# The setup of a gated cross-attention block: the context's own layer norm, and another order of the products

## The chip, the cores and the metric

The kernel runs on one core of one Trainium2 chip. A core has TensorE (PE in the profile; its weight loads are PEld), VectorE (DVE), ScalarE (ACT), GpSimd (POOL) and SyncE (SP), which only issues transfers here. Each works through its own list of instructions in order; semaphores hold an instruction until another engine has done its part. The metric is the time of one execution on the device in microseconds, as the median of several runs.

## The reference, cut to what matters

A block of a Flamingo-like network: gated cross-attention of x (2 x 1024 x 256) to a context (2 x 77 x 256), then a gated FFN with a top-k mask.

```python
def _L0_xattn_ref(x, context, Wq, Wkv, Wo, null_kv, q_scale, k_scale, ...):
    xn = layer_norm(x, ln_in_g, ln_in_b)          # x itself is layer-normed before the call
    cn = layer_norm(context, ln_ctx_g, ln_ctx_b)
    q = xn @ Wq
    k, v = jnp.split(cn @ Wkv, 2, axis=-1)
    q, k, v = (split_heads(q), split_heads(k), split_heads(v))   # 16 heads of 64
    k = jnp.concatenate([k, nk], axis=2)          # a null key and value: 78 keys
    v = jnp.concatenate([v, nv], axis=2)
    q = l2_normalize(q) * q_scale
    k = l2_normalize(k) * k_scale
    attn = jax.nn.softmax(jnp.einsum('bhid,bhkd->bhik', q, k) * 8.0, axis=-1)
    out = jnp.einsum('bhik,bhkd->bhid', attn, v)
    out = out.transpose(0, 2, 1, 3).reshape(B, N, INNER) @ Wo
    return layer_norm(out, ln_out_g, ln_out_b)
x = x + tanh(g_xattn[0]) * _L0_xattn_ref(_layernorm(x), ctx_1024, ...)
x = x + tanh(g_ffn[0]) * _L0_ffn_ref(_layernorm(x), Wm, Wp, Wc1, Wc2)
```

## The kernel before, in words

The 2,048 rows of x are 16 tiles of 128 rows, eight for each of the two batches; two tiles together are a chunk (there are eight), whose rows are turned on TensorE into columns. Numbers that need more than one pass are split into a high and a low part (`Ah` and `Al`, `VWh` and `VWl`, `xnh` and `xnl`, `Wqh` and `Wql`), and `three` multiplies high by high, low by high and high by low (lines 1335 to 1337).

The kernel has a setup and then a loop over the tiles. The setup makes four things.

- The context: its layer norm (`first_norm` on VectorE, together with that of the first four tiles of x), its scaled copy `cz`, the turn on TensorE (line 1399), the copy `cT` with gain and bias, and then keys and values as products with `Wkv_s` (lines 1408 and 1422).
- The keys folded into the query weights: `wq_times_keys`, twelve steps n = 0 to 11 (line 1453). ScalarE takes each from PSUM as the high part (`a_high`), VectorE makes the low part (`a_low`).
- The values folded into the output weights: `values_times_wo`, ten steps (line 1475), with `values_out` on ScalarE and `values_low` on VectorE. Before, they use the PSUM banks 2, 3, 7 and 5 in turn.
- The queries of the first tiles, `queries(i)` (lines 1335 to 1337), which serve only for the length of each query: ScalarE squares them (`squares`), VectorE sums (`sum_squares`). The queries of tiles 4 and 5 need chunk 2 of x: z from ScalarE (`first_z(1)`), the turn on TensorE (`turn_x(2)`, line 1355), `xf` from VectorE (`xn_whole`, line 1009), `xnh` from ScalarE (`xn_high`, line 704), `xnl` from GpSimd (`xn_low`, line 558).

After them come the first scores (lines 1335 to 1337 again, with `Ah` and `Al`), and the loop: scores, softmax, attention, output norm, FFN. GpSimd clears the padded buffers of the blocked keys (`KB`, line 552) and of the blocked values (`VB`, line 553) at the very start, in one memset each.

The order of the work is written out by hand: at the end of each engine's part stands a list of calls, and each helper waits on counters of the others. There is no scheduler. A semaphore counts what has been done in the order of its engine's list: `a_lo` the low parts of the keys' products, `vw_lo` those of the values' products, `squared` the squared tiles, `nbx_ready` the layer norms of x, `zeroed` the memsets.

Of the kernel before, what the change touches and what calls it, by code (L numbers as in the profile page):

```python
# [8 lines left out]
ALU = mybir.AluOpType  # L9
# [6 lines left out]
LN_EPS = 1e-5  # L16
# [33 lines left out]
def flamingo_block(nc, x, ctx_in, g_xattn, g_ffn, Wq, Wkv, Wo, null_kv, q_scale, k_scale,  # L50
# [11 lines left out]
    CT = 4  # L62
# [22 lines left out]
    with es:  # L85
# [221 lines left out]

        nbx_ready, z_ready, z_more, pe_xT, xn_full, xn_hi, xn_lo = map(
# [234 lines left out]
        def _(pool):  # L543
# [9 lines left out]
            pool.memset(VB[:, :, :, :], 0.0).then_inc(zeroed, 1)  # L553
# [72 lines left out]
        def _(act):  # L626
# [10 lines left out]
            def first_z(g):  # L637

                act.wait_ge(nbx_ready, g + 1)
                if g:  # L640
                    act.wait_ge(pe_xT, 2)
                for t in range(CT * g, CT * g + CT):
# [25 lines left out]
            def values(g):  # L668
                i0, n = VG[g]
                act.wait_ge(zeroed, 2)  # L670
# [133 lines left out]

            first_z(0)
# [17 lines left out]
            first_z(1)  # L823
            for n in range(3):
                a_high(n)
            squares(3)
            for n in range(3, 6):
                a_high(n)
            query_norms(0)
            xn_high(2)  # L830
            xn_high(3)
            squares(4)
            for n in range(6, 12):
                a_high(n)
            squares(5)
            norm_x(4)
            for n in range(len(VWJ)):
                values_out(n)
# [106 lines left out]
        def _(dve):  # L945
# [8 lines left out]
            def variances_in(b0, n, ctx):  # L954
                if ctx:
                    put(dve.tensor_scalar(vr_x[0:J, 0, 0:B], mv_x[0:J, 0:B, 1], LN_EPS, None, ALU.add))
# [3 lines left out]
            def first_norm():  # L960

                dve.memset(vr_x[:, :, 0:B], 1.0).then_inc(filled, 1)
                dve.memset(mv_x[:, 0:B, :], 0.0).then_inc(filled, 1)
                dve.wait_ge(filled, 2)
                dve.wait_ge(ctx_dma, 16)
                for b in range(B):
                    put(dve.bn_stats(st_x[0:J, b, :], cx[:, b, :]))
                dve.wait_ge(x_in[0], 16)
                for k in range(CT):
                    (put if k < CT - 1 else do)(dve.bn_stats(st_x[:, B + k, :], resid[:, k, :]))  # L970
                for b in range(B):
                    put(dve.bn_aggr(mv_x[0:J, b, :], st_x[0:J, b, :]))
                for k in range(CT):
                    (put if k < CT - 1 else do)(dve.bn_aggr(mv_x[:, B + k, :], st_x[:, B + k, :]))
                variances_in(B, CT, True)
                rsqrt(dve, do, rs_all[:, 0:B + CT], vr_x[:, 0, 0:B + CT], vr_x[:, 1, 0:B + CT])
                dve.scalar_tensor_tensor(nb_all[:, 0:B + CT], mv_x[:, 0:B + CT, 0], -1.0, rs_all[:, 0:B + CT],
# [10 lines left out]
            def later_norm():  # L988
# [4 lines left out]
                variances_in(0, n, False)  # L993
# [3 lines left out]

            def context():
                for b in range(B):
                    dve.tensor_scalar(cz[:, b, :], cx[:, b, :], rs_all[0:J, b:b + 1], nb_all[0:J, b:b + 1],  # L1000
                                      ALU.mult, ALU.add).then_inc(cz_ready, 1)
# [97 lines left out]
            def context_turned():  # L1099
                dve.wait_ge(pe_czT, 1)  # L1100
                for k in range(DK):
                    dve.tensor_scalar(cT[:, k, :], ps[:, 5, B * J * k:B * J * k + B * J],
                                      cx_gb[:, 0, k:k + 1], cx_gb[:, 1, k:k + 1],
# [688 lines left out]
```

## Time and profile before

| | before |
|---|---|
| median of 3 runs | 371.39 us (371.26 to 371.43) |
| the profiled execution | 369.44 us |
| its span, first to last instruction | 367.6 us |
| TensorE busy | 333.5 us, 91% of the span |
| VectorE, ScalarE, GpSimd busy | 234.3, 163.8, 104.2 us |
| mean granted clock of TensorE | 0.96 of full speed |

An engine's busy share is an average over the setup, the loop and the end. Which engine holds the others up has to be read for each stretch by itself: from the idle time of TensorE, from the instruction that ended it, and from the clock that TensorE was granted after it. Matmuls are pipelined, so the distance from one start to the next is what a product costs, and the duration in a row is longer.

### The profile page before, as it was taken

The page shows a single profiled execution, that of the slowest core. Times are in us where ns is not written, and L with a number is a line of the kernel's source. Part 1 is how long each engine was busy: PE and PEld are TensorE (multiplying, and loading weights), DVE is VectorE, ACT ScalarE, POOL GpSimd, SP SyncE. Part 2 cuts the span into 40 slices and gives each one's busy share as a digit, 9 for nine tenths or more (in the row PEclk, how much of TensorE's full clock was granted, in tenths as well). Part 3 has the DMA queues.
Part 4 walks back from the last instruction along what each step waited for, and adds up shares of the span by engine and source line. Part 5 has one row for each costly group of instructions (what it writes and reads, how often), then busy time and mean ns, then how long its engine had stood idle before and what let it go on. Part 6 is the DMA issues. An engine that isn't in the chain of part 4 may idle for free.

```text
span 367.6 us, 5281 instructions
## 1 busy us (share of the span) xinstructions
PE 333.5 (91%) x2022; PEld 296.3 (81%) x2022; DVE 234.3 (64%) x515; ACT 163.8 (45%) x329; POOL 104.2 (28%) x98
## 2 busy tenths in 40 slices
PE   0499839999999999999799999999999799999993
PEld 0268728888899999999789899999999787873993
DVE  2858764445776879886887875667765446522545
ACT  3566734434445454455466444344473246402110
POOL 8220012001414535343425624223424220000121
PEclk9999978999999999999899999999999899985998
DMA  5980000005000000000000000000000070000011
GB/s 196 382 276 0 3 0 2 0 10 220 0 0 2 1 2 3 0 0 3 0 3 0 2 0 2 0 0 2 2 1 3 0 196 5 0 2 0 0 59 60
DMA packets 9651, 13.17 MB, mean 36 GB/s; under 512 B 955, under 2 KB 8537, under 8 KB 9561
## 3 DMA queue, kind: packets, MB, share of 16 engines
q1 hardware_dynamic: 9265, 12.81, 10.5%
q8 instruction: 17, 0.28, 0.3%
q14 instruction: 9, 0.07, 0.1%
q10 hardware_dynamic: 296, 0.01, 0.0%
q0 software_dynamic: 64, 0.01, 0.0%
HBM read 10.72 MB, written 2.10 MB: 35 GB/s over the span
## 4 chain that ended last, share of the span: by engine, by line
PE 81%; DVE 10%; ACT 4%; DMA 2%; issue 1%; POOL 1%; SPq 0%; ACTq 0%; DVEq 0%; POOLq 0%
PE ps L1335 21%; PE ps L1337 20%; PE ps L1336 20%; PE ps L1525 5%; PE ps L1475 4%; PE ps L1681 3%; PE ps L1408 2%; DMA resid<-in_x_dram 2%; PE ps L1453 1%; PE ps L1422 1%; DVE small L986 1%; DVE small L1014 1%; PE ps L1671 1%; PE ps L1540 1%; DVE xf L1009 1%
## 5 line engine op out<-in xcount | busy, mean ns | idle before, releaser
L564 POOL TENSOR_TENSOR E<-E,small 128x1248 f32<-128x1248 f32 x16 | 36.4, 2277 | 56.9 <-DVE small L1051 56.9
L1335 PE MATMUL ps<-VWh,ph 128*128 128x256 f32 x160 | 48.0, 300 | 4.8 <-DVE pl L1089 4.6
L768 ACT ACTIVATE ph<-ps 128x512 fp32r<-128x512 f32 (+1 forms) x48 | 23.5, 524 | 52.3 <-PE ps L1525 52.3
L1337 PE MATMUL ps<-VWh,pl 128*128 128x256 f32 x160 | 46.5, 291 | 0.0
L1336 PE MATMUL ps<-VWl,ph 128*128 128x256 f32 x160 | 46.4, 290 | 0.0
L1335 PEld LDWEIGHTS ps<-VWh,ph 128*128 128x128 f32 x160 | 31.8, 199 | 7.2 <-issue 6.2
L1089 DVE TENSOR_TENSOR pl<-ps,ph 128x512 fp32r<-128x512 f32 (+1 forms) x48 | 27.1, 593 | 15.7 <-ACT ph L768 15.7
L1335 PE MATMUL ps<-Ah,xnh 128*128 128x390 f32 (+1 forms) x96 | 33.9, 354 | 0.0
L1336 PE MATMUL ps<-Al,xnh 128*128 128x390 f32 (+1 forms) x96 | 33.8, 352 | 0.0
L1337 PE MATMUL ps<-Ah,xnl 128*128 128x390 f32 (+1 forms) x96 | 33.8, 352 | 0.0
L1335 PE MATMUL ps<-Wqh,xnh 128*128 128x512 f32 x64 | 27.5, 430 | 6.5 <-DVE xf L1009 6.4
L1336 PEld LDWEIGHTS ps<-VWl,ph 128*128 128x128 f32 x160 | 31.8, 199 | 0.2
L1337 PEld LDWEIGHTS ps<-VWh,pl 128*128 128x128 f32 x160 | 31.7, 198 | 0.0
L1042 DVE TENSOR_TENSOR E<-ps,small 128x390 f32<-128x390 f32 (+1 forms) x48 | 26.5, 585 | 5.4 <-PE ps L1337 5.2
L1014 DVE TENSOR_REDUCE small<-sq 128x16 f32<-128x1024 f32 x16 | 19.5, 1219 | 16.1 <-ACT sq L712 16.0
L574 POOL TENSOR_TENSOR u<-u,G 128x256 f32<-128x256 f32 x16 | 11.8, 738 | 57.6 <-ACT u L751 57.6
L1335 PE MATMUL ps<-Wph,hh_a 128*128 128x256 f32 x96 | 27.6, 288 | 0.0
L558 POOL TENSOR_TENSOR xnl<-xf,xnh 128x512 fp32r<-128x512 f32 x8 | 10.4, 1305 | 59.0 <-ACT xnh L704 59.0
L1336 PE MATMUL ps<-Wpl,hh_a 128*128 128x256 f32 x96 | 27.1, 283 | 0.0
L1337 PE MATMUL ps<-Wph,hl_a 128*128 128x256 f32 x96 | 27.1, 283 | 0.0
L1049 DVE TENSOR_REDUCE small<-E 128x16 f32<-128x1248 f32 x16 | 23.2, 1451 | 5.6 <-ACT E L735 5.5
L1336 PE MATMUL ps<-Wql,xnh 128*128 128x512 f32 x64 | 25.8, 403 | 0.0
(189 smaller groups left out, 831.2 us busy)
## 6 DMA issues: line engine op xcount, KB each, us to landing
resid<-in_x_dram SPq DMA_DIRECT2D x4, 512.0 KB, 7.9
Wkv_s<-in_L_xattn_Wkv_dram SPq DMA_DIRECT2D x2, 1024.0 KB, 8.7
out_dram<-yo SPq DMA_DIRECT2D x3, 512.0 KB, 4.9
wq_raw<-in_L_xattn_Wq_dram SPq DMA_DIRECT2D x1, 1024.0 KB, 8.7
wqT<-in_L_xattn_WqT_dram SPq DMA_DIRECT2D x1, 1024.0 KB, 13.9
Wo_s<-in_L_xattn_Wo_dram SPq DMA_DIRECT2D x1, 1024.0 KB, 15.7
wp_raw<-in_L_ffn_Wp_dram SPq DMA_DIRECT2D x1, 1024.0 KB, 5.7
wm_raw<-in_L_ffn_Wm_dram SPq DMA_DIRECT2D x1, 1024.0 KB, 7.8
```

Source lines behind the costliest of these rows:

```text
L564: pool.tensor_tensor(E[:, t % 2, 0:PACK].rearrange("p (h j) -> p h j", h=HEADS), E[:, t % 2, 0:PACK].rearrange("p (h j) -> p h j", h=HEADS ...
L574: do(pool.tensor_tensor(u[:, s % 2, :], u[:, s % 2, :], G[:, :], ALU.mult))
L768: act.activation(ph[:, k0:k1, :], ps[:, BT[n % 2], 0:P * (k1 - k0)].rearrange("p (m t) -> p m t", t=P), ACT.Copy).then_inc(p_hi, 1)
L1014: dve.tensor_reduce(ss[:, HEADS * i:HEADS * i + HEADS], sq[:, :].rearrange("p (h d) -> p h d", d=HD), AX.X, ALU.add).then_inc(ss_ready, 1)
L1042: dve.tensor_tensor(E[:, t % 2, KEYS * h0:KEYS * (h0 + n)].rearrange("p (h j) -> p h j", h=n), ps[:, BS[g], 0:KEYS * n].rearrange("p (h j) ...
L1049: do(dve.tensor_reduce(den[:, t % 2, :], E[:, t % 2, 0:PACK].rearrange("p (h j) -> p h j", h=HEADS), AX.X, ALU.add))
L1089: dve.tensor_tensor(pl[:, k0:k1, :], ps[:, BT[n % 2], 0:P * (k1 - k0)].rearrange("p (m t) -> p m t", t=P), ph[:, k0:k1, :].bitcast(F32), A ...
L1335: pe.matmul(dst, lh, rh, start=first, stop=False)
L1336: pe.matmul(dst, lh, rl, start=False, stop=False)
L1337: return pe.matmul(dst, ll, rh, start=False, stop=last)
L1475: mm = pe.matmul(ps[:, VW_BANK[n], D * r:D * r + D], VB[:, i, b, at:at + P], Wo_s[:, i, :], start=i == pairs[0], stop=i == pairs[-1])
L1525: mm = pe.transpose(ps[:, BT[n % 2], P * (m - k0):P * (m - k0) + P], E[:, s % 2, P * m:P * m + P], ident[:, :])
```

## The change

The layer norm of the context becomes a chain of its own on VectorE (`context_norm`), ahead of that of the first x. `cz` and `cT` are made by ScalarE (`context`, `context_turned`), and not by VectorE. The memset of `VB` is cut into four and waits for the first x's norm. In the setup the products of the values are mixed among those of the keys, and those of the keys and half of those of the values stand ahead of the queries of tile 4 (the fifth queries). The values' products use two PSUM banks in turn, and chunks 2 and 3 of x and the queries of tile 4 other banks than before. The waits are renumbered to suit.

The start, with the context's chain (cut):

```diff
-        XB = (4, 7, 2, 3, 6, 1, 1, 1)
+        XB = (4, 7, 0, 1, 6, 1, 1, 1)
-        VW_BANK = [(2, 3, 7, 5)[n % 4] for n in range(len(VWJ))]
-        QP = [(0, 1), (2, 3), (2, 3), (0, 1), (2, 3)] + [(0, 1)] * (TILES - 5)
+        VW_BANK = [(2, 3)[n % 2] for n in range(len(VWJ))]
+        QP = [(0, 1), (2, 3), (2, 3)] + [(0, 1)] * (TILES - 3)
...
-            pool.memset(VB[:, :, :, :], 0.0).then_inc(zeroed, 1)
+            pool.wait_ge(nbx_ready, 1)
+            for i in range(0, PAIRS, 2):
+                pool.memset(VB[:, i:i + 2, :, :], 0.0).then_inc(zeroed, 1)
...
+            def context():
+                act.wait_ge(nbc_ready, 1)
+                for b in range(B):
+                    act.activation(cz[:, b, :], cx[:, b, :], ACT.Identity, scale=rs_all[0:J, b:b + 1],
+                                   bias=nb_all[0:J, b:b + 1]).then_inc(cz_ready, 1)
+
+            def context_turned():
+                act.wait_ge(qk_ready, 1)
+                act.wait_ge(pe_czT, 1)
+                for k in range(DK):
+                    act.activation(cT[:, k, :], ps[:, 5, B * J * k:B * J * k + B * J], ACT.Identity,
+                                   scale=cx_gb[:, 0, k:k + 1], bias=cx_gb[:, 1, k:k + 1]).then_inc(cT_ready, 1)
...
+            def context_norm():
+
+                dve.wait_ge(ctx_dma, 16)
+                for b in range(B):
+                    (put if b < B - 1 else do)(dve.bn_stats(st_x[0:J, b, :], cx[:, b, :]))
+                for b in range(B):
+                    (put if b < B - 1 else do)(dve.bn_aggr(mv_x[0:J, b, :], st_x[0:J, b, :]))
+                do(dve.tensor_scalar(vr_x[0:J, 0, 0:B], mv_x[0:J, 0:B, 1], LN_EPS, None, ALU.add))
+                rsqrt(dve, do, rs_all[0:J, 0:B], vr_x[0:J, 0, 0:B], vr_x[0:J, 1, 0:B])
+                dve.scalar_tensor_tensor(nb_all[0:J, 0:B], mv_x[0:J, 0:B, 0], -1.0, rs_all[0:J, 0:B],
+                                         ALU.mult, ALU.mult).then_inc(nbc_ready, 1)
...
+            context_norm()
+            first_stats(0, 2)
+            parameters()
+            first_stats(2, CT)
             first_norm()
-            context()
-            parameters()
-            context_turned()
             xn_whole(0)
```

`first_stats` and the new `first_norm` are the old steps for x alone: four statistics, four aggregates, the variance, the eleven steps of `rsqrt`, the bias.

TensorE's waits and list, with those of the other engines cut alike:

```diff
-                    pe.wait_ge(squared, 5)
-                elif n == 2:
-                    pe.wait_ge(a_lo, 9)
-                elif n == 3:
-                    pe.wait_ge(a_lo, 10)
-                elif n >= 4:
-                    pe.wait_ge(vw_lo, n - 3)
+                    pe.wait_ge(squared, 3)
+                elif n >= 2:
+                    pe.wait_ge(vw_lo, n - 1)
...
             queries(3)
-            for n in range(3, 6):
+            wq_times_keys(3)
+            values_times_wo(0)
+            for n in range(4, 7):
                 wq_times_keys(n)
+            values_times_wo(1)
             turn_x(2)
             turn_x(3)
+            wq_times_keys(7)
+            wq_times_keys(8)
+            values_times_wo(2)
+            for n in range(9, 12):
+                wq_times_keys(n)
+            for n in range(3, 6):
+                values_times_wo(n)
             queries(4)
-            for n in range(6, 12):
-                wq_times_keys(n)
+            values_times_wo(6)
+            values_times_wo(7)
             queries(5)
-            for n in range(len(VWJ)):
-                values_times_wo(n)
+            values_times_wo(8)
+            values_times_wo(9)
             queries(6)
```

ScalarE's list at the start, before; `z` is the first x, `Wqh` the high part of the query weights:

```order
L634 ACT_TABLE_LOAD
L643 ACTIVATE z<-resid,small 128x256 [waits nbx_ready]
L643 ACTIVATE z<-resid,small 128x256 x3
L648 ACTIVATE Wqh<-wq_raw 128x1024 [waits wq_in]
L704 ACTIVATE xnh_61<-xf 128x512 [waits xn_full]
L648 ACTIVATE Wqh<-wq_raw 128x1024 [waits wq_in]
```

and after:

```order
L637 ACT_TABLE_LOAD
L652 ACTIVATE cz<-cx,small 77x256 [waits nbc_ready]
L652 ACTIVATE cz<-cx,small 77x256
L659 ACTIVATE cT<-ps,small 128x154 [waits pe_czT,qk_ready]
L659 ACTIVATE cT<-ps,small 128x154
L646 ACTIVATE z<-resid,small 128x256 [waits nbx_ready]
L646 ACTIVATE z<-resid,small 128x256 x3
L664 ACTIVATE Wqh<-wq_raw 128x1024 [waits wq_in]
```

Four activations for the context stand ahead of the first x's; VectorE has lost its own four.

TensorE's list behind the queries of tile 3, before; `KB,wqT` are products of the keys, `ident,z` turns of x, `Wqh,xnh` the fifth queries:

```order
L1453 MATMUL ps<-KB,wqT 128x156 x3
L1453 MATMUL ps<-KB,wqT 128x156 [waits a_lo]
L1453 MATMUL ps<-KB,wqT 128x156 x2
L1453 MATMUL ps<-KB,wqT 128x156 [waits a_lo]
L1453 MATMUL ps<-KB,wqT 128x156
L1355 MATMUL ps<-ident,z 128x128 [waits squared,z_first]
L1355 MATMUL ps<-ident,z 128x128 x3
L1355 MATMUL ps<-ident,z 128x128 [waits z_first]
L1355 MATMUL ps<-ident,z 128x128 x3
L1335 MATMUL ps<-Wqh,xnh_65 128x512 [waits xn_full,xn_lo,xn_hi]
```

and after, where `Wo_s,VB` are products of the values:

```order
L1484 MATMUL ps<-KB,wqT 128x156 x3
L1502 MATMUL ps<-Wo_s,VB 128x256 [waits wo_in,squared,nullv_put,vb_ready]
L1502 MATMUL ps<-Wo_s,VB 128x256 x2
L1484 MATMUL ps<-KB,wqT 128x156 [waits a_lo]
L1484 MATMUL ps<-KB,wqT 128x156 x2
L1484 MATMUL ps<-KB,wqT 128x156 [waits a_lo]
L1484 MATMUL ps<-KB,wqT 128x156
L1484 MATMUL ps<-KB,wqT 128x156 [waits a_lo,kb_put]
L1484 MATMUL ps<-KB,wqT 128x156 x2
L1502 MATMUL ps<-Wo_s,VB 128x256 x4
L1388 MATMUL ps<-ident,z 128x128 [waits squared,z_first]
L1388 MATMUL ps<-ident,z 128x128 x3
```

A values' product stands between the first two waits for `a_lo` and the products that feed them, and the turns of x come a keys' and two values' products later.

ScalarE's list from the last high parts ahead of the query norms to the fifth squares, before; `Ah` and `VWh` are high parts, `small` the query norms, `xnh` chunks of x:

```order
L693 ACTIVATE Ah_77<-ps 128x468 [waits pe_a] x2
L693 ACTIVATE Ah_77<-ps 128x312 [waits pe_a]
L719 ACTIVATE small<-small 128x64 [waits rq_max]
L722 ACTIVATE small<-small 128x64 [waits act_chain]
L704 ACTIVATE xnh_65<-xf 128x512 [waits xn_full]
L704 ACTIVATE xnh_67<-xf 128x512 [waits xn_full]
L712 ACTIVATE sq<-ps 128x1024 [waits ss_ready,pe_q]
```

and after, from the second values' product:

```order
L715 ACTIVATE VWh_81<-ps 128x512 [waits pe_vwp]
L709 ACTIVATE Ah_78<-ps 128x468 [waits pe_a]
L720 ACTIVATE xnh_65<-xf 128x512 [waits xn_full]
L709 ACTIVATE Ah_78<-ps 128x312 [waits pe_a]
L715 ACTIVATE VWh_81<-ps 128x512 [waits pe_vwp]
L735 ACTIVATE small<-small 128x64 [waits rq_max]
L738 ACTIVATE small<-small 128x64 [waits act_chain]
L709 ACTIVATE Ah_78<-ps 128x468 [waits pe_a]
L720 ACTIVATE xnh_67<-xf 128x512 [waits xn_full]
L709 ACTIVATE Ah_78<-ps 128x468 [waits pe_a]
L709 ACTIVATE Ah_78<-ps 128x312 [waits pe_a]
L715 ACTIVATE VWh_81<-ps 128x512 [waits pe_vwp] x2
```

The two chunks `xnh` now stand among the keys' and values' high parts, with the query norms between them.

## Rows read from the trace of the kernel before

**Rows 1.** Waits of TensorE after 84 us: total, times, longest (us).

```profile
PE ps L1335 <- DVE pl L1089: 4.6, 2, 2.5
```

**Rows 2.** Stretches: length, each engine's busy us (instructions), granted clock, transfers.

```profile
47.00:54.00 7.00, 0.69 (x7) 0.45 (x5) 4.59 (x12) 1.59 (x6) 1.26 (x1) 0.82 0.00 0
54.00:58.30 4.30, 4.25 (x10) 3.41 (x11) 0.00 (x0) 0.57 (x1) 3.10 (x3) 0.50 0.00 0
80.00:170.00 90.00, 89.49 (x558) 82.43 (x557) 66.41 (x131) 42.88 (x77) 34.48 (x28) 1.00 0.07 24
174.00:182.00 8.00, 5.89 (x33) 5.41 (x32) 6.66 (x10) 4.26 (x8) 4.36 (x4) 0.79 0.00 1
```

**Rows 3.** Waits of TensorE up to 84 us, as in rows 1.

```profile
PE ps L1335 <- DVE xf L1009: 6.4, 1, 6.4
PE ps L1399 <- DVE cz L1000: 5.5, 1, 5.5
PE ps L1453 <- DVE Al L1137: 1.7, 1, 1.7
```

**Rows 4.** Chain of waits, 14 to 84 us: start, us, what.

```profile
14.71 0.85 PE ps L1355 x4
...
20.09 0.44 PE ps L1355 x4
...
54.05 0.77 PE ps L1335
...
59.01 2.92 PE ps L1453 x22
...
66.27 14.68 PE ps L1475 x68
...
83.72 0.21 PE ps L1335
```

**Rows 5.** Order of time, up to 16 us: start, us, engine, line, operation [idle before].

```profile
2.91 2.20 POOL L552 MEMSET KB<- 128x2496 f32 x1
...
4.36 0.75 DVE L967 BATCH_NORM_STATS2 small<-cx 77x6 f32<-77x256 f32 x2 [3.44 <-DMA cx<-in_ctx_dram]
...
5.03 5.61 POOL L553 MEMSET VB<- 128x6592 f32 x1
...
9.52 1.15 DVE L957 TENSOR_SCALAR small<-small 128x4 f32<-128x4 f32 x1
...
12.95 0.17 DVE L977 SCALAR_TENSOR_TENSOR small<-small 128x6 f32<-128x6 f32 x1
13.15 2.08 ACT L643 ACTIVATE z<-resid,small 128x256 f32<-128x256 f32 x4 [5.76 <-DVE small L977]
```

**Rows 6.** Durations by kind, setup: busy us, mean ns; last row: ns least/median/most.

```profile
L1143 DVE TENSOR_TENSOR VWl<-ps,VWh 128x512 fp32r<-128x512 f32 x10 | 6.9, 692 | 6.8 <-ACT VWh L699 6.8
L699 ACT ACTIVATE VWh<-ps 128x512 fp32r<-128x512 f32 x10 | 6.0, 596 | 7.4 <-PE ps L1475 7.4
...
L693 ACT ACTIVATE Ah<-ps 128x468 fp32r<-128x468 f32 x8 | 4.2, 558 | 1.0 <-PE ps L1453 0.9
...
L704 ACT ACTIVATE xnh<-xf 128x512 fp32r<-128x512 f32 x4 | 2.5, 626 | 5.5 <-DVE xf L1009 5.5
...
L1009 DVE TENSOR_SCALAR xf<-ps,small x16: 535/536/545, 15.6 to 142.6; 128x256 f32<-128x256 f32 x16
```

**Rows 7.** Order of time, 22 to 45 us, as rows 5.

```profile
22.47 1.27 POOL L558 TENSOR_TENSOR xnl<-xf,xnh 128x512 fp32r<-128x512 f32 x1 [3.60 <-ACT xnh L704]
...
27.90 0.50 PE L1335 MATMUL ps<-Wqh,xnh 128*128 128x512 f32 x1
...
41.97 2.08 ACT L643 ACTIVATE z<-resid,small 128x256 f32<-128x256 f32 x4 [2.01 <-DVE small L995]
...
42.54 0.96 PE L1453 MATMUL ps<-KB,wqT 128*128 128x156 f32 x6
...
44.52 1.59 DVE L1137 TENSOR_TENSOR Al<-ps,Ah 128x468 fp32r<-128x468 f32 x3 [1.46 <-ACT Ah L693]
```

More of the change, by code:

```diff
@@ L803, in wp_high @@
                 act.activation(Wph[:, 4 * h:4 * h + 4, :], wp_raw[:, 4 * h:4 * h + 4, :], ACT.Copy).then_inc(wp_hi, 1)
+            context()
+            context_turned()
             first_z(0)
@@ L822, in _ @@
             squares(2)
-            first_z(1)
             for n in range(3):
                 a_high(n)
+            first_z(1, 0, 2)
             squares(3)
+            a_high(3)
+            values_out(0)
+            first_z(1, 2, 4)
+            for n in range(4, 7):
+                a_high(n)
+            values_out(1)
+            a_high(7)
+            xn_high(2)
+            a_high(8)
+            values_out(2)
+            query_norms(0)
+            a_high(9)
+            xn_high(3)
+            a_high(10)
+            a_high(11)
             for n in range(3, 6):
[L828 to L831, printed above, removed]
+                values_out(n)
             squares(4)
-            for n in range(6, 12):
-                a_high(n)
+            values_out(6)
+            values_out(7)
             squares(5)
             norm_x(4)
-            for n in range(len(VWJ)):
-                values_out(n)
+            values_out(8)
+            values_out(9)
             squares(6)
@@ L952, in parameters, with variances_in @@
                 dve.tensor_scalar(qk, sc2[:, 0:1], sc2[:, 1:2], SCALE, ALU.mult, ALU.mult).then_inc(qk_ready, 1)
-            def variances_in(b0, n, ctx):
-                if ctx:
-                    put(dve.tensor_scalar(vr_x[0:J, 0, 0:B], mv_x[0:J, 0:B, 1], LN_EPS, None, ALU.add))
+            def variances_in(b0, n):
                 do(dve.tensor_scalar(vr_x[:, 0, b0:b0 + n], mv_x[:, b0:b0 + n, 1], 1.0 + LN_EPS, LN_EPS * LN_EPS,
                                      ALU.mult, ALU.add))
[L960 to L964, printed above, removed]
+            def context_norm():
@@ L968, in first_norm, with first_stats @@
+                dve.scalar_tensor_tensor(nb_all[0:J, 0:B], mv_x[0:J, 0:B, 0], -1.0, rs_all[0:J, 0:B],
+                                         ALU.mult, ALU.mult).then_inc(nbc_ready, 1)
+            def first_stats(k0, k1):
                 dve.wait_ge(x_in[0], 16)
[L969 to L972, printed above, removed]
+                for k in range(k0, k1):
+                    put(dve.bn_stats(st_x[:, B + k, :], resid[:, k, :]))
@@ L996, in later_norm @@
                                          ALU.mult, ALU.mult).then_inc(nbx_ready, 1)
[L998 to L1001, printed above, removed]
             def xn_whole(c):
@@ L1097, in xc_low @@
                                       xch[f][:, h, :].bitcast(F32), ALU.subtract).then_inc(xc_lo, 1)
[L1099 to L1103, printed above, removed]
-                                      ALU.mult, ALU.add).then_inc(cT_ready, 1)
             def null_values():
-                dve.wait_ge(zeroed, 2)
+                dve.wait_ge(zeroed, 1 + PAIRS // 2)
                 for s in range(2):
@@ L1185, in _ @@
             sum_squares(2)
-            for n in range(3):
+            for n in range(4):
                 a_low(n)
+            values_low(0)
             sum_squares(3)
             sums_max(0)
+            for n in range(4, 7):
+                a_low(n)
+            values_low(1)
+            xn_whole(2)
+            a_low(7)
+            a_low(8)
+            values_low(2)
+            query_norms(0)
+            xn_whole(3)
+            for n in range(9, 12):
+                a_low(n)
             for n in range(3, 6):
-                a_low(n)
-            query_norms(0)
-            xn_whole(2)
-            xn_whole(3)
+                values_low(n)
             sum_squares(4)
-            for n in range(6, 12):
-                a_low(n)
+            values_low(6)
+            values_low(7)
             sum_squares(5)
-            for n in range(len(VWJ)):
-                values_low(n)
+            values_low(8)
+            values_low(9)
             sum_squares(6)
@@ L1346, in turn_x @@
                 elif c == 2:
-                    pe.wait_ge(squared, 3)
+                    pe.wait_ge(squared, 4)
                 elif c == 4:
@@ L1374, in queries @@
                         pe.wait_ge(xn_full, DK * 4)
-                    elif i == 5:
-                        pe.wait_ge(squared, 4)
                     else:
```

24 lines of the change are left out of this document (13 added, 11 removed).

## The prediction, made before the changed kernel ran

> **What bounds the kernel now.** I read the table of stretches first, to see where TensorE rests. From 84 us to the end it hardly does: its longest waits there sum to 4.6 us in two places [rows 1]. The setup is different: TensorE is busy 0.69 of the 7 us from 47 us, and the 4.3 us that follow run at a granted clock of 0.50, the lower of its two levels (1.2 GHz) [rows 2]. The list of who waits for whom gives the causes: 6.4 us before the fifth queries, for VectorE's `xf`, and 1.7 us before a product of the keys, for VectorE's low part `Al` [rows 3]. The chain of waits then shows that TensorE does not stop again between 54.05 us and the first scores at 83.72 us [rows 4]. So what a change in the setup saves on TensorE before 83.72 us arrives at the end of the program one for one, since everything behind it keeps its order.
>
> **The sum that I compare with.** The profiled execution took 369.44 us, with a span of 367.6 us. The median of the runs is 371.39 us, 1.95 us above it. I work out a saving in the profiled execution and take it off the median.
>
> **The start: context and first queries.** Before, VectorE normalises context and the first x together. A `TENSOR_SCALAR` there takes 1.15 us and ends at 10.67 us, just after GpSimd's 5.61 us memset of `VB`, which ends at 10.64 us; from there the last of eleven more steps is reached at 12.95 us, 0.20 us each [rows 5]. Now the context's chain runs alone. Context arrives for VectorE at 4.36 us as before; two statistics take 0.75 [rows 5], two aggregates 0.3 (estimated), and thirteen small steps at 0.20 end at about 8.1 us. `KB`'s memset ends at 5.11 us [rows 5], before the first `TENSOR_SCALAR` of this chain, and the next memset waits for the first x's norm. Behind it come the statistics of four tiles of x (two pairs at 0.7), the parameters (two steps, 0.4), aggregates 0.4 and thirteen steps at 0.20: the first x's norm is done at about 12.95 us, against 13.12 before (12.95 + 0.17, rows 5). The second chain eats nearly all that the memset gives back.
>
> The row does not say why that step took 0.98 us more than a normal one. Its end and the memset's lie 0.03 us apart [rows 5], so I count the 0.98 us as the memset's, gone with it. If they had another cause and stayed, the norm would come at 13.9 us, the start about 0.8 us later than before, and the total would be 362.4 us. The Trainium skill, SBUF — State Buffer (Who interferes with whom), says that a `tensor_scalar` in a two-port mode and a GpSimd instruction exclude each other for the whole of an instruction; by that rule the delay was the memset's, and would come back for any such step that the four later pieces meet. VectorE's list from 13 to 19 us has none from SBUF alone: two `xf` from PSUM and two splits with two inputs.
>
> ScalarE scales the context: two activations of 77x256. It does 128x256 in 0.52 us (2.08 for four, rows 5), so about 9.2 us. TensorE's four transposes take no longer than the four of x, 0.85 [rows 4], to 10.0 us; ScalarE's two scaled copies of 154 columns are not in the trace on that engine; its 512-column eviction takes 0.60 [rows 6], so at most 1.2 for both, and whatever they take is hidden if `cT` comes before 14.9 us. I take 0.8, so 10.8 us. On TensorE the first turn of x still stands ahead of the keys. It needs two tiles of z: 12.98 + 1.08 = 14.06 us, and 0.85 us of transposes before the clock rises [rows 4] give 14.95. The keys start at 14.98 us, and not at 15.56 (14.71 + 0.85) behind the same transposes. Those 0.6 us are partly spent at half speed (before, the keys' first eight products take 4.5 us, to the turn at 20.09, rows 4), so the gain is 0.3 to 0.6; I take 0.35.
>
> **The memset that moves.** In four pieces it costs, by the line through 2.20 us for 2,496 and 5.61 us for 6,592 elements [rows 5], 1.49 us a piece, 6 us in all: GpSimd is busy from 13 to 19 us. Behind it in GpSimd's queue stands the first `xnl`, which begins near 19.1 now. The only reader in a hurry is the second `xf`, due at about 20.4 us by then. The second `xnl` was done at 23.74 us and the queries that wait for it began at 27.9 [rows 7], so 4 us of delay are covered, by the keys' and values' products on TensorE. VectorE's `xf`, the only other operation beside the memset with one source, lasted 535 to 545 ns in all sixteen cases [rows 6]. Cost: nothing, as long as the delay stays under 4 us.
>
> **The setup reordered.** From 42.54 us [rows 7] to 83.72 us [rows 4] TensorE used 41.2 us. Its work in there: 48 products of the keys at 2.92/22 = 0.133 us, 6.4; two turns at 0.44, 0.9; three queries at 83.72 − 80.95 = 2.77 (the values' products end at 66.27 + 14.68), 8.3; and the values' products 14.7 [rows 4]. That is 30.3 us. So 10.9 us were rest, refilling and half clock: 1.7 + 6.4 of waits [rows 3], 2.2 where the fifth queries took 59.01 − 54.05 = 4.96 us and not 2.77 [rows 4], and 0.6 around the waits.
>
> What of this comes back? The new order puts five of the ten values' products and all keys' products ahead of the fifth queries. I walked the three queues from 42.2 us (42.54 less 0.35), each step at its row's length.
>
> First wait, for `Al`. ScalarE now does the first three high parts before it turns to z, at about 40.8 us; VectorE is held by the norm of the later x until 41.6 us (z began at 41.97 behind it, rows 7) and by a sum of squares to 42.8, so its first low part is out at about 43.3. TensorE does one keys' product (0.8) and one values' product (6 at 0.216, 1.3) first and comes to the waiting one at 44.2. The 1.7 us go. The next two need low parts of 43.8 and 44.4 us (1.59 for three, rows 7) and come at 45.0 and 45.5. The first turn comes at 48.1 us and needs `squared` from 43.7: no wait.
>
> Second wait, the fifth queries. VectorE writes `xf` for them at about 49.4 and 53.7 us, GpSimd's `xnl` (1.27, rows 7) follows by 52.4 and 56.7, while TensorE has keys' and values' products until 56.7 us. What is late next is the sixth values' product, since two PSUM banks now serve all ten: it needs the low part of the fourth. From the end of the third product, 51.6 us, the chain is: ScalarE's high part 0.6, two small steps of the query norms 0.55 and VectorE's three 0.75 (estimated at the pace of rows 5), two `xf` 1.0, `xnh` 0.63, the last two high parts 0.95, the fourth values' high part 0.6 and its low part 0.69 [rows 6], with some 0.3 for hand-overs: 6.1 us, to 57.7. TensorE has 2.1 + 1.7 + 1.3 = 5.1 us for it. A new wait of about 0.9 us, with 0.2 to refill; it could be 0 or 2.5. After it the fifth queries find all they need at about 59.1 us, and the rest (two values' products between each pair of queries) has a low part ready each time by over 1 us. With no rest above 1 us I expect the full clock throughout.
>
> Scores then begin at 42.2 + 30.3 + 1.1 = 73.6 us, not 83.72. **Sum: 10.1 us saved**; 359.3 for a profiled execution, **361.3 us** for the median. Two loads of the FFN's weights, released by the last values' product, start 10 us earlier, as does all that waits for them.
>
> **Rivals.**
> *The clock in the main stage falls elsewhere.* In the loop one rest is followed by half speed: from 174 to 182 us the granted clock is 0.79, which is 3.4 us at the lower level and costs 1.7 us [rows 2]. A second such place follows the other wait of rows 1. The same waits shorter or earlier could leave the clock up. The Trainium skill, TensorE: Matmul & The Clock Gate (Part 1), says that the activity window is free-running and not reset by a kernel's start; by that rule a shift of 10 us can move which rests are punished. Against it: the three runs lie within 0.17 us. With one place gone 359.6, with both 357.9, with a new one 363.0 us.
>
> *The hand-overs come out longer.* Between 42.7 and 57.6 us VectorE has about 14.5 us of work, so little slack. If each of three more values' or keys' products waited for a full round (high part 0.6, low part 0.69, hand-overs 0.1), 4.2 us of the saving go: 365.5 us. For it: the two banks; against it: before, with four banks and ScalarE nearly idle, each round fitted in a product's time.
>
> *Slower: the clock does not rise at the start.* TensorE's context transposes now stand alone at 9.2 us, with a rest behind them to 14.1. If the clock stayed at half speed from there, each us of work would cost half a us; the saving is gone after 20.2 us of it. From 17 us, where it rose before, up to 42 it would be 25 us: 12.5 lost, 373.8 us. Against it: before, it rose within the first keys' products after a rest of 5.5 us [rows 3], and stayed at 1.00 over 90 us of nearly unbroken work [rows 2].
>
> **How the numbers follow.** The forecast, 359.8 to 362.9 us, gets 0.65. The clock elsewhere 0.17 (0.11 below, 0.06 above), longer hand-overs 0.13, the clock at the start 0.02, and 0.03 for what I have not thought of. The range 358.7 to 364.4 us leaves out most of the hand-overs' case and the far end of the clock's, about 0.13. A measurement of this kernel can tell about 0.2%, 0.74 us, from no change. Faster by more than that: 0.95; within it 0.02; slower 0.03.
>
> **What would show it.** Right: the context's scaled copy on ScalarE at about 8 us and `cT` before 11, keys near 15 us; no `TENSOR_SCALAR` of a us in VectorE's chain; no wait of TensorE over 2 us between 42 and 73 us, granted clock 1.00 there; a small wait before the sixth values' product; scores near 73.6 us, and then the loop as long as before. Wrong: waits for `VWl` or `Al` that add up to several us; a first `xf` or `Wql` stretched beside the memset; the stage after the first scores more than 1.5 us longer or shorter than the 283.9 us (367.6 − 83.72) of before.

## The result, and the profile after

The changed kernel took 359.52 us (median of 4 runs, 359.38 to 360.01) against 371.32 us before (4 runs, 370.87 to 371.43): a ratio of 0.970, 95% interval 0.9681 to 0.972. The forecast was 361.3 us, with a range of 358.7 to 364.4. The profiled execution took 359.63 us, its span 357.6 us.

The same four stretches after, in the columns of [rows 2]:

```profile
47.00:54.00 7.00, 7.00 (x47) 6.59 (x46) 5.85 (x13) 4.49 (x11) 1.27 (x1) 1.00 0.01 2
54.00:58.30 4.30, 3.70 (x20) 2.98 (x18) 3.56 (x9) 2.48 (x5) 2.12 (x2) 1.00 0.00 0
80.00:170.00 90.00, 87.37 (x558) 80.76 (x558) 69.44 (x141) 46.42 (x85) 36.27 (x30) 1.00 0.00 1
174.00:182.00 8.00, 6.25 (x38) 5.58 (x38) 6.76 (x16) 5.17 (x10) 2.19 (x3) 1.00 0.00 1
```

TensorE (the first pair) is busy for all of the 7 us in which it did 0.69 us of work before, and the 4.3 us that followed at a granted clock of 0.50 are at 1.00. The windows are the same; what is done in them is not, for the changed setup is further on by then.

Its waits up to 76 us, then those behind, as in [rows 3] and [rows 1]:

```profile
PE ps L1423 <- DMA rows<-in_L_xattn_null_kv_dram: 8.1, 1, 8.1
PE ps L1388 <- ACT z L646: 3.9, 1, 3.9
PE ps L1430 <- ACT cz L652: 0.7, 1, 0.7
PE ps L1502 <- DVE VWl L1166: 0.6, 1, 0.6
...
PE ps L1368 <- DVE pl L1119: 4.6, 2, 2.5
PE ps L1552 <- issue: 1.7, 1, 1.7
```

The waits for `xf` (6.4 us) and `Al` (1.7 us) are gone. The first of these rows stands at the very start and was 8.1 us before too; those for z and `cz` take the place of the 5.5 us for `cz`. Behind the start one new wait stands in the setup: 0.6 us for `VWl`, ahead of the sixth values' product. The loop has another new one, 1.7 us on line 1552, which the prediction did not speak of.

The chain of waits, which answers to [rows 4]:

```profile
13.76 1.12 PE ps L1388 x4
14.87 5.55 PE ps L1439 x8
20.42 0.44 PE ps L1388 x4
...
58.20 1.56 PE ps L1502 x6
...
74.07 0.21 PE ps L1368
```

The keys start 0.7 us earlier than before (14.87 against 14.71 + 0.85 in [rows 4]), and yet their first eight passes end 0.33 us later, at 20.42 against 20.09. The first scores come at 74.07 and not at 83.72 us: 9.65 us saved up to there. The rest takes 357.6 − 74.07 = 283.5 us, against 283.9.

The start in order of time, which answers to [rows 5]:

```profile
5.42 0.17 DVE L995 TENSOR_SCALAR small<-small 77x2 f32<-77x2 f32 x1
...
7.95 1.09 ACT L652 ACTIVATE cz<-cx,small 77x256 f32<-77x256 f32 x2 [0.27 <-DVE small L997]
...
9.97 0.85 ACT L659 ACTIVATE cT<-ps,small 128x154 f32<-128x154 f32 x2 [0.93 <-PE ps L1430]
...
12.61 2.08 ACT L646 ACTIVATE z<-resid,small 128x256 f32<-128x256 f32 x4 [1.79 <-DVE small L1012]
12.63 5.71 POOL L556 MEMSET VB<- 128x1648 f32 x4 [7.53 <-DVE small L1012]
18.32 1.66 POOL L561 TENSOR_TENSOR xnl<-xf,xnh 128x512 fp32r<-128x512 f32 x1
```

No `TENSOR_SCALAR` of a microsecond is left, `cT` is ready at 10.8 us, z begins 0.54 us earlier, and the moved memset ends at 18.3 us, as the first `xnl` begins.

### The profile page after: what moved, and what is told of

Its sections match the earlier page's. It is cut to its first block, busy times and chain, and to the rows that moved or that the text cites. A ratio compares the mean times of both kernels' runs of the same rounds, so it can differ in the third digit from the quotient of the medians.

```text
span 357.6 us, 5296 instructions
## 1 busy us (share of the span) xinstructions
PE 330.7 (92%) x2022; PEld 293.4 (82%) x2022; DVE 233.8 (65%) x521; ACT 165.1 (46%) x333; POOL 104.4 (29%) x101
## 4 chain that ended last, share of the span: by engine, by line
PE 85%; DVE 8%; ACT 3%; issue 2%; DMA 1%; POOL 1%; ACTq 0%
PE ps L1368 22%; PE ps L1369 21%; PE ps L1370 21%; PE ps L1552 5%; PE ps L1502 3%; PE ps L1718 3%; PE ps L1439 3%; PE ps L1484 2%; PE ps L1453 1%; PE ps L1708 1%; DMA cx<-in_ctx_dram 1%; PE ps L1388 1%; PE ps L1567 1%; POOL E L567 1%; DVE over L1348 1%
## 5 line engine op out<-in xcount | busy, mean ns | idle before, releaser
L1368 PE MATMUL ps<-VWh,ph 128*128 128x256 f32 x160 | 46.6, 291 | 4.7 <-DVE pl L1119 4.6
L1370 PE MATMUL ps<-VWh,pl 128*128 128x256 f32 x160 | 45.2, 283 | 0.0
L1369 PE MATMUL ps<-VWl,ph 128*128 128x256 f32 x160 | 45.2, 283 | 0.0
L1368 PEld LDWEIGHTS ps<-VWh,ph 128*128 128x128 f32 x160 | 30.5, 190 | 7.2 <-issue 6.2
L1369 PEld LDWEIGHTS ps<-VWl,ph 128*128 128x128 f32 x160 | 30.6, 191 | 0.3
L1370 PEld LDWEIGHTS ps<-VWh,pl 128*128 128x128 f32 x160 | 30.5, 191 | 0.0
L577 POOL TENSOR_TENSOR u<-u,G 128x256 f32<-128x256 f32 x16 | 11.8, 736 | 56.1 <-ACT u L767 56.1
L1044 DVE TENSOR_REDUCE small<-sq 128x16 f32<-128x1024 f32 x16 | 19.5, 1218 | 12.0 <-ACT sq L728 11.9
L1370 PE MATMUL ps<-Wqh,xnl 128*128 128x512 f32 x64 | 25.1, 392 | 0.0
```

The lines of the kernel that those rows point to most:

```text
L577: do(pool.tensor_tensor(u[:, s % 2, :], u[:, s % 2, :], G[:, :], ALU.mult))
L1044: dve.tensor_reduce(ss[:, HEADS * i:HEADS * i + HEADS], sq[:, :].rearrange("p (h d) -> p h d", d=HD), AX.X, ALU.add).then_inc(ss_ready, 1)
L1368: pe.matmul(dst, lh, rh, start=first, stop=False)
L1369: pe.matmul(dst, lh, rl, start=False, stop=False)
L1370: return pe.matmul(dst, ll, rh, start=False, stop=last)
```

## The experiments

The table has every run. "Second turn" is the start of the turn of x's second chunk (20.42 us above), "scores" that of the first scores, both in the profiled execution; "behind" is the span less that.

| run | median us (range, runs) | second turn | scores | between | behind |
|---|---|---|---|---|---|
| before | 371.32 (370.87 to 371.43, 4) | 20.09 | 83.72 | 63.63 | 283.9 |
| before_again | 370.22 (369.56 to 371.30, 12) | 20.73 | 84.65 | 63.92 | 284.1 |
| context_only | 369.50 (368.54 to 371.43, 12) | 19.49 | 83.34 | 63.85 | 283.8 |
| order_only | 360.53 (360.46 to 360.96, 5) | 20.97 | 74.63 | 53.66 | 283.9 |
| memset_early | 364.77 (363.94 to 365.34, 5) | 25.02 | 78.68 | 53.66 | 283.9 |
| changed kernel | 359.52 (359.38 to 360.01, 4) | 20.42 | 74.07 | 53.65 | 283.5 |
| after_again | 360.01 (358.94 to 360.53, 5) | 19.30 | 72.97 | 53.67 | 284.0 |
| warm_start | 359.04 (358.30 to 359.29, 5) | 17.73 | 71.39 | 53.66 | 285.8 |
| keys_first | 359.10 (358.70 to 359.84, 5) | – | 72.52 | – | 285.2 |
| queries_fifth_earlier | 358.50 (357.91 to 360.34, 6) | 20.66 | 73.69 | 53.03 | 282.2 |
| combined | 358.10 (356.01 to 360.16, 6) | 19.31 | 72.30 | 52.99 | 285.3 |
| combined_search_beside | 356.12 (355.70 to 357.34, 5) | 17.77 | 70.78 | 53.01 | 284.7 |
| no_added_work | 358.51 (355.34 to 359.32, 5) | 19.55 | 72.59 | 53.04 | 280.7 |
| memset_early_two_inputs | 365.35 (1) | 25.34 | 79.03 | 53.69 | 284.3 |

The runs of the kernel before beside the first group (before_again to memset_early) had a median of 370.91 us (369.47 to 371.71, 23 runs), beside the second (after_again to queries_fifth_earlier) 370.82 (11 runs).

### The two halves of the change

**order_only**: the hunks of the order and the banks alone.

> The kernel before with the new order of the setup and its banks alone; context, its scaling on VectorE and the one early memset of VB stay as they were. Theory A (the saving is the order's, the start gives nothing): scores near 73.7 us, total 359.2 to 359.9 us, the same as the whole change. Theory B (the context's part carries over 1 us): 360.5 us or more. By the prediction's own terms (9.75 us from the order, 0.35 from the start) it would be 361.6 against a median of 371.39, 0.35 us above the whole change.

**context_only**: the other hunks alone.

> The kernel before with the context's own norm, its scaling on ScalarE and the later memset alone; the setup's order stays. Theory A: the keys start 0.7 us earlier on TensorE, but more of their passes run at the lower clock, so that they end 0.3 us later; the 6.4 us wait for xf is set by VectorE's norm of the later x and absorbs it: 371.0 to 371.7 us, no difference. Theory B (the start gives what the prediction took, 0.35 us): 370.9 us. Rival C: the shift by a few tenths moves a half-speed stretch of the main stage, then 1.7 us more or less: 369.6 or 373.

Measured: 360.53 us, ratio to before 0.9729 (0.9708 to 0.9751), and 369.50 us, 0.9976 (0.9958 to 0.9995). So the order brings 10.4 us, and the context's part 0.7 (against before_again) to 1.4 us (against the runs of before beside it); on top of the new order it is 0.5 us by after_again's median and 1.0 by the changed kernel's first. All of this is at the edge of what can be told apart. Order_only is theory B by its number, on the edge of it. Context_only came out well below theories A and B and 0.1 us below rival C's 369.6; C's mechanism is not seen, for in its trace the time behind the scores is as before. From the second turn to the first scores each kernel with the old order needs 63.6 to 63.9 us, and each with the new one 53.65 to 53.69 where the fifth queries stay in place, whatever its start did. The order is worth about 10.1 us there (the means, 63.80 − 53.66), and nothing of it is lost or won behind the scores in these two traces: 283.8 and 283.9 us.

The wait that theory A called the absorber in context_only is still there:

```profile
PE ps L1347 <- DVE xf L1027: 6.4, 1, 6.4
```

It absorbs little or nothing. In the chain of waits VectorE's way to that `xf` begins with the squares of the first queries:

```profile
30.35 1.04 ACT sq L728
...
52.29 1.00 DVE xf L1027 x2
```

So TensorE's start moves it as a whole: the second turn and the scores come earlier together, by 0.6 and 0.4 us against before, by 1.2 and 1.3 against before_again.

### The memset and VectorE's small steps

**memset_early**: the four memsets follow the one of `KB` at once.

```diff
-            pool.wait_ge(nbx_ready, 1)
             for i in range(0, PAIRS, 2):
```

> The whole change, but the four memsets of VB follow the one of KB at once instead of waiting for the norm of x: they run from 5.1 to about 10.9 us beside VectorE's two chains of small steps. Theory A (a memset delays a one-source step of VectorE that reads and writes SBUF, as the prediction took the 0.98 us): at least two TENSOR_SCALAR of the chains take 0.5 to 1.5 us instead of 0.17, z begins 0.8 to 2.5 us later than at 12.61, total 0.5 to 2 us above the whole change. Theory B (the 0.98 us had another cause): all TENSOR_SCALAR stay at 0.17 us, z at 12.6, total within 0.4 us of the whole change.

Measured: 364.77 us, ratio 0.984 (0.9816 to 0.9863), 5.2 us above the 359.52. VectorE, then GpSimd, in order of time:

```profile
5.31 5.47 DVE L994 TENSOR_SCALAR small<-small 77x2 f32<-77x2 f32 x1
10.81 0.17 DVE L42 TENSOR_SCALAR small<-small 77x2 int32<-77x2 int32 x1
```

```profile
5.02 5.73 POOL L555 MEMSET VB<- 128x1648 f32 x4
```

Theory A is right about the cause, and too small; it is one step that is held, and not two. This step on 77 rows of two numbers takes 5.47 us, from its start to the end of the fourth memset at 10.75, and z begins at 17.81 us and not at 12.61. Cutting the memset into four gave VectorE no gap.

**memset_early_two_inputs**: in that kernel, this step with another instruction.

```diff
-                do(dve.tensor_scalar(vr_x[0:J, 0, 0:B], mv_x[0:J, 0:B, 1], LN_EPS, None, ALU.add))
+                do(dve.scalar_tensor_tensor(vr_x[0:J, 0, 0:B], mv_x[0:J, 0:B, 1], LN_EPS, mv_x[0:J, 0:B, 1], ALU.add, ALU.max))
```

> The run memset_early with one step changed: VectorE adds the small constant to context's variance with SCALAR_TENSOR_TENSOR (two inputs, the same value) and not with TENSOR_SCALAR. Theory A (only a step with one source from SBUF has to wait for GpSimd's memsets): this step takes 0.17 us, and the next one, L42's TENSOR_SCALAR on integers, takes the 5.2 us until 10.8 instead. Theory B (any small step of this chain waits, whatever its operation): the SCALAR_TENSOR_TENSOR takes the 5.4 us. Rival C (GpSimd's port is given up between two memsets): a step takes at most 1.5 us. The total stays near 364.5 us in A and B.

```profile
5.30 0.16 DVE L994 SCALAR_TENSOR_TENSOR small<-small 77x2 f32<-77x2 f32 x1
5.49 5.30 DVE L42 TENSOR_SCALAR small<-small 77x2 int32<-77x2 int32 x1
10.82 0.17 DVE L43 TENSOR_SCALAR small<-small 77x2 int32<-77x2 int32 x1
```

Theory A, in the one run that there is (365.35 us): the step with two inputs is not held, the next `TENSOR_SCALAR` is, and VectorE is not let in between two memsets (rival C falls). One input alone does not make the difference: in before, four aggregates of one input each took 0.34 us from 9.07 us, in the middle of the memset of `VB` (5.03 to 10.64 us). That explains the 1.15 us of [rows 5] as the prediction did; the step that was held there was the same one on 77x2 elements, with the one of [rows 5] right behind it:

```profile
9.45 1.22 DVE L956 TENSOR_SCALAR small<-small 77x2 f32<-77x2 f32 x1
```

It also shows what the move of the memset is for: an own chain for the context would run straight into it.

### The spread of one kernel

**before_again** and **after_again**: both kernels unchanged.

> The kernel before once more, unchanged, for the spread of its span and clock: its first profile was 1.9 us under the median of its runs. Theory A (a stretch at half speed that falls in some executions and not in others): runs fall in two groups, near 369.4 and near 371.3 us, the granted clock about 0.005 lower in the slower, and a profile of a slow one shows one more stretch of 3.4 us at half speed, or a longer one. Theory B (the profiled execution itself is different): all timed runs near 371.3, and the profile again near 369.4.

> The changed kernel once more, unchanged, beside the others of this group. Theory A (executions differ by the moment at which the clock rises at the start and by which rests of the loop are followed by half speed): runs spread over 359.4 to 361 us, the keys' first eight passes take between 4.5 and 5.6 us, and the loop of this trace may show the two half-speed stretches that the first trace of the changed kernel lacked. Theory B (the order decides them): 359.4 to 360.0 us again, no half-speed stretch near 178 or 290 us, 5.5 us for the eight passes.

Neither theory of before_again holds whole. The 35 timed runs of this kernel beside the first group go from 369.47 to 371.71 us. None lies between 370.31 and 370.72, 15 lie below and 20 above; but each part is 0.8 to 1.0 us wide, three of the 31 later runs fall at 370.4 to 370.6, and the mean granted clock is not lower in the upper part (0.961 or 0.962 in all but three runs there, 0.960 or 0.961 below). Whether these are two groups stays open. The first profile, at 369.44, was quicker than all 35; this one took 370.73. Its chain, beside [rows 4]:

```profile
15.58 5.15 PE ps L1408 x8
20.73 0.44 PE ps L1355 x4
...
54.66 0.77 PE ps L1335
...
59.93 2.92 PE ps L1453 x22
```

The keys' first eight passes took 5.15 us and not 4.50, and the fifth queries at half speed 59.93 − 54.66 = 5.27 and not 4.96. These two make 0.96 of the 1.3 us between the two executions; so far theory A was right, for both are longer stretches at half speed. In the changed kernel the second place no longer exists; the first does, and after_again fell better there, as its theory A allowed:

```profile
14.73 4.57 PE ps L1439 x8
19.30 0.44 PE ps L1388 x4
```

At full rate these passes take 3.43 us (the second eight do, in every trace whose chain shows them). Taking half rate up to one moment and full rate behind it, the surplus gives that moment: 14.73 + 2 x (4.57 − 3.43) = 17.0 us here, 19.1 in the first trace of the changed kernel, 17.7 in that of before, 19.5 in order_only, and at the latest, where the keys start near 15 us, 19.7 (queries_fifth_earlier, 5.87 us). It differs by execution, and both starts have early and late ones. The Trainium skill, TensorE: Matmul & The Clock Gate (Part 1), says that the same kernel differs from run to run in how many matmuls run at the lower clock; these traces agree.

After_again also shows the loop's two half-speed places that the first trace of the changed kernel lacks. The two stretches in after_again, and then in the changed kernel (columns of [rows 2]):

```profile
160.00:180.00 20.00, 17.65 (x103) 15.98 (x102) 16.81 (x36) 10.92 (x22) 6.67 (x7) 0.91 0.00 0
270.00:290.00 20.00, 17.54 (x125) 16.88 (x124) 8.89 (x30) 7.08 (x19) 5.82 (x8) 0.91 0.21 47
```

```profile
160.00:180.00 20.00, 16.13 (x104) 14.62 (x103) 17.53 (x35) 10.36 (x21) 6.51 (x7) 1.00 0.00 0
270.00:290.00 20.00, 17.54 (x135) 16.81 (x135) 9.93 (x34) 8.27 (x22) 6.20 (x9) 1.00 0.23 57
```

What they cost is read from marks in the chain of waits, after_again first, then the changed kernel:

```profile
177.63 0.23 issue
...
273.01 1.29 DVE xcl_a L1126 x2
...
313.38 3.48 PE ps L1708 x32
```

```profile
177.19 1.75 issue
...
274.09 1.29 DVE xcl_a L1126 x2
...
312.93 3.77 PE ps L1708 x32
```

From the first scores to `xcl_a` it is 200.0 us in both (273.01 − 72.97 and 274.09 − 74.07). In the twelve traces read for it, it is 199.97 to 200.09, and three of them (the changed kernel, queries_fifth_earlier, combined) run at 1.00 from 160 to 180 us. So the first place costs nothing: at full speed TensorE comes earlier to the wait on line 1552 and stands there 1.75 us. From `xcl_a` to the pooled matmuls it is 40.4 and 38.8 us: the second place costs 1.5 (queries_fifth_earlier, without it too, has 38.85 us). The changed kernel's first trace then loses 1.0 us again behind that mark (357.6 − 312.93 = 44.7 against 357.0 − 313.38 = 43.6 us), where the last stage runs at half speed for longer: from 330 to 340 us its granted clock is 0.85, against 0.95.

### What bounds the new setup

**warm_start**: transposes of the identity around the two early turns.

```diff
+            idle_work(26)
             turn_parameters()
             context_turn()
+            idle_work(28)
             turn_x(0)
```

> The changed kernel with 26 transposes of the identity ahead of the parameters' turn and 28 behind the context's turn, into a bank that nobody reads, so that TensorE is busy from about 2 to 13 us. Theory A (the keys' half speed comes from TensorE's rest before them): the first turn takes 0.44 us and not 1.12, the keys' first eight passes 3.43 us and not 4.5 to 5.6, together 1.7 to 2.7 us earlier, and all of it arrives at the end: 356.9 to 357.9 us, with a smaller spread. Theory B (the rise is not tied to the work before): the passes stay at 4.5 us or more, 359.5 us or, where the added work delays the first turn, more. Rival C (VectorE's chain for the later x takes the gain): the passes get faster, but TensorE waits as much longer before 60 us, 359.5 us.

```profile
13.64 0.66 PE ps L1388 x4
14.30 3.43 PE ps L1439 x8
17.73 0.44 PE ps L1388 x4
```

Theory A for the start: all eight passes at full rate, scores at 71.39 us, 1.6 to 2.7 us earlier. But the median fell only 1.0 us against after_again (359.04 against 360.01), and this trace is no shorter than after_again's, which was the quickest of its five: the end behind the scores took 1.8 us more, all of it behind the start of the pooled matmuls. That is a loss that theory A denied and that rival C put in the wrong place. Whether every execution pays it isn't shown.

**keys_first**: `keys(0)` ahead of `turn_x(0)`.

> The changed kernel with the first batch's keys ahead of the first turn of x on TensorE: cT is ready at 10.8 us, the first turn waits for z until 13.76. Theory A (TensorE is the bound from its first long work on): the keys start at about 11.0 us, 2.9 us of rest go, part of them at half speed: 1.5 to 2.9 us saved, 356.6 to 358.0 us. Theory B (the chain through xf, Wql and xnl is the bound, and it now begins about 2 us later): the first queries wait for xnl or Wql, 359.0 to 360.5 us.

```profile
10.78 6.37 PE ps L1439 x8
17.14 0.45 PE ps L1388 x4
```

```profile
PE ps L1368 <- ACT sq L728: 1.1, 1, 1.1
```

By its number theory B: 359.10 us, ratio 0.9688 (0.9666 to 0.9711). The 3.9 us wait for z is gone, but the passes take 6.37 us, mostly at half rate, and the later `xf` puts ScalarE's and VectorE's chain on the path, up to a wait of 1.1 us; it stands before the third queries, and not before the first. The scores come at 72.52 us, 0.45 and 1.55 earlier than in the two traces of the changed kernel, and the end behind them took 1.2 us more than in after_again.

**queries_fifth_earlier**: the fifth queries ahead of the sixth values' product, ScalarE's and VectorE's lists to suit.

```diff
-            for n in range(3, 6):
+            for n in range(3, 5):
                 values_times_wo(n)
             queries(4)
+            values_times_wo(5)
             values_times_wo(6)
```

> The changed kernel with the fifth queries ahead of the sixth values' product, which waits 0.6 us for a low part, and its high and low parts behind the fifth squares on ScalarE and VectorE. Theory A (that wait is on TensorE's path and nothing else is late there): no wait between 56 and 60 us, 0.6 us saved, 358.9 us. Theory B (ScalarE's and VectorE's queues are full there and the wait moves to the eighth product): a wait of 0.4 to 0.8 us near 63 us, 359.5 us.

Theory A: no wait for `VWl` is left in its trace, and from the second turn to the scores it takes 53.03 us instead of 53.66, 0.63 saved. The median, 358.50 us, moved by more (1.5 us against after_again), but the ranges of single runs overlap.

**combined**: the edits of warm_start and queries_fifth_earlier; **combined_search_beside**: and the 32 pooled matmuls among those of the tenth output tile; **no_added_work**: the last without the added transposes.

```diff
-            for k in range(DK):
-                for j in range(FT):
-                    mm = pe.matmul(ps[:, BC[0], B * k:B * k + B], wp_raw[:, j, P * k:P * k + P], hb[:, j, :],
...
+            project(9, pooled).then_inc(search_pe, 1)
```

> The changed kernel with both of the edits that helped alone: the added transposes at the start (scores at 71.4 us in that trace, against 73.0 and 74.1 in two traces of the changed kernel) and the fifth queries ahead of the sixth values' product (no wait there). Theory A (both gains lie on TensorE's path of the setup and add): scores at 70.9 to 71.0 us, median 357.3 to 358.4 us. Theory B (the loop gives them back, as it did in the run with the added transposes, 285.8 us behind the first scores against 283.5 and 284.0): the scores come at 71 us, but the median stays at 358.5 us or above.

> The run combined, and in the last stage the 32 pooled matmuls with two columns each stand between the matmuls of the tenth output tile (three of it, then two of them), instead of alone. Theory A (the half speed from about 313 to 332 us follows those 3.5 us of tiny matmuls): the search takes 5.3 us and not 10.6, the granted clock stays above 0.9 there, and 5 to 8 us go: 349 to 353 us. Theory B (the search itself, with its waits and six products of 64 rows, lets the clock fall): granted clock 0.5 through the search as before, at most 2 us saved, 355 to 358 us.

> The run combined_search_beside without the transposes added at the start: the changed kernel with the fifth queries earlier and the pooled matmuls beside the tenth tile. Theory A (the added transposes are worth the 1 to 2.7 us that they gave the first scores): 357 to 358.5 us. Theory B (a start at half speed moves later clock changes and the loop's end gives back most): 355.7 to 356.7 us.

Combined ran from 356.0 to 360.2 us. Its median, 358.10, lies in theory A's range; the scores of its trace, at 72.30 us, are in neither theory's. In this profiled execution the added transposes met the lower clock themselves and delayed the turn of x by 1.8 us against warm_start:

```profile
8.00:12.00 4.00, 3.10 (x18) 3.02 (x18) 3.56 (x21) 1.84 (x4) 0.00 (x0) 0.51 1.02 411
12.00:16.00 4.00, 4.00 (x23) 3.86 (x22) 0.47 (x4) 3.03 (x5) 3.41 (x3) 0.63 1.04 377
```

Combined_search_beside is the fastest median of all, 356.12 us, ratio to before 0.9608 (0.9587 to 0.9629), in theory B's range: the search (the first row below) kept its length at half speed, so the tiny matmuls alone did not cause it. In no_added_work part of the search ran at full speed:

```profile
318.57 10.60 PE ps L1731 x12
```

```profile
318.92 8.39 PE ps L1725 x12
```

The second of the two is no_added_work's profiled execution, its quickest, 355.34 us; its median is 358.51, at the upper end of theory A, but over a spread of 4 us. What decides the clock in that last stage stays open.

## Why the prediction was right

**The order, 9.75 of the 10.1 us.** Right, by its own steps: both waits went, the granted clock is 1.00 from 42 to 74 us, and the new wait came where the walk put it, 0.6 us up to 58.20 and not 0.9. Measured, the order is worth about 10.1 us. The scores came at 74.07 and not 73.6 us because the walk started 0.7 us later than I had it; its length was 31.2 us, against the 31.4 of the sum:

```profile
42.87 0.96 PE L1484 MATMUL ps<-KB,wqT 128*128 128x156 f32 x6
```

The rival of longer hand-overs did not come: behind the start no wait of the setup is over 0.6 us. One slip does not touch the sum: six of the ten values' products stand ahead of the fifth queries, and not five, or half; the walk has the sixth in its right place.

**The start, 0.35 us.** The steps were right (`cT` at 10.8, keys at 14.9 us, the 0.98 us the memset's); the size is not one number. The first trace gives a loss of 0.33: the norm came some 0.4 us earlier than reckoned, but the four transposes took 1.12 us and not 0.85, and the rate doubled late. The rival of a clock that stays down did not come: the second eight passes, from 20.86 us, take 3.43 us. Over the five traces with the new chain and no other change of the start the second turn comes at 19.88 us on average, over the three with the old at 20.60: 0.7 us gained, with single traces 1.4 us apart.

**The memset that moves, nothing.** Right: it ends at 18.3 us, the two `xf` beside it keep to 545 ns at most, and no wait of TensorE follows it.

**The loop as long as before, 283.9 us.** Right as a sum (283.5). The rival of the clock priced each half-speed place at 1.7 us. The first proved free, for a wait stands behind it; the second costs 1.5. In the first trace both were gone, a rival's case and not the forecast's, and the last stage gave two thirds of the 1.5 back. That the span of this trace fell by 10.0 us, next to the 10.1 of the sum, is in part luck: 0.33 us lost at the start and 0.35 won behind the scores cancel.

**From the profiled execution to the median.** This step put the forecast 1.8 us too high. I took the 1.95 us between the two as fixed; in the changed kernel the profiled execution lies 0.1 us above the median. Before's profile was one of its quickest executions; slower ones lose more, among other places at the fifth queries, which the new order takes out of the lower clock. The three runs within 0.17 us, which I held against the rival of the clock, were too few to show this spread: 35 runs fill 2.2 us. Order and start as measured sum to 10.1 + 0.7 = 10.8 us, and between the medians of the second group it is 370.82 − 360.01 = 10.8. The 11.8 us of the first comparison, of four runs each, hold about 1 us more that I cannot assign.

## What to carry to other kernels

When TensorE waits for one engine's late chain, work that depends on something else can be moved in front of the wait and is worth up to the length of it, and here also the half clock behind it. Measure such a change between two marks in the trace: six traces gave 53.65 to 53.69 us there, while whole executions of one kernel differed by 2 us. Before a stretch at half speed is priced, look whether a wait stands behind it. And a small step on VectorE that shares its time with a GpSimd memset should be checked by its kind of instruction first.

## What the runs showed of the chip

- A `TENSOR_SCALAR` of 77x2 elements took 5.47 us beside four memsets in a row, and the `SCALAR_TENSOR_TENSOR` in its place 0.16. The Trainium skill, SBUF — State Buffer (Who interferes with whom), says that a `tensor_scalar` in a two-port mode and a GpSimd instruction exclude each other for the whole of an instruction; here the step was held over four, and in which mode it ran no run shows.
- A granted clock of 1.00 early in the span proves little. The stretch from 16 to 20 us of the changed kernel reads

```profile
16.00:20.00 4.00, 4.00 (x7) 1.24 (x6) 2.34 (x2) 2.17 (x3) 3.97 (x3) 1.00 1.09 348
```

while the keys' eight passes around it take 5.55 us and not 3.43. The transfers (the last number, 348 GB/s) are not the cause: in combined, beside 348 GB/s in the same window, eight passes from 15.88 us take 3.43 us. And combined's record does show the lower level early, 0.51 from 8 and 0.63 from 12 us. So at the start of a span the spacing of like products is the safer reading.
